# Count matrix of a graph kernel: windows of four nodes with two fixed batches each, instead of windows of eight with a loop over pairs

### What does this kernel compute?

```python
dst = minimum((12500 * uniform(400000) ** 2.0).astype(int32), 99999); sort edges by dst
# layer 0: Gaussian weights of the edge attributes, three kernels
gauss = exp(sum(-0.5 * diff * diff / (EPS + sigma ** 2), axis=-1))
msg = einsum('eko,ek->eo', (x[src] @ g).reshape(E, K, 64), gauss)
aggr = segment_sum(msg, dst) / maximum(cnt, 1) + x @ root_w + bias
x = layernorm(x + silu(aggr + x))
# layer 1: two SAGE convolutions on the same edges
def sage(h, W_self, W_neigh, b):
    return h @ W_self + (segment_sum(h[src], dst) / maximum(deg, 1)) @ W_neigh + b
x = layernorm(x + sage(relu(sage(x, ...)), ...))
```

### What does the change do?

Windows are four nodes wide, so that a window's counts and its column of row totals (396 columns) fill one bank, and two windows make a unit. Each window takes exactly two batches, in straight-line code with buffers fixed when the kernel is built; the matmul of the first batch starts the accumulation, so the zeroing matmuls are gone. Windows with more than two batches stand on a list of the tile, made in the prologue. After the units of a tile VectorE waits for their evictions, goes through the list (at least one entry, a dummy if the list is empty), lets TensorE count the rest in a bank of its own through a single buffer, and adds it to the stage; then it takes the maximum of the totals, and only then is the tile stored. The tables come from histograms by one-hots and a few matmuls in place of the 64 comparisons. The rare planes are built per tile in the stage buffer and stored in pieces of seven rows of 128 nodes. TensorE now sums the first chunk of the next tile before the list.

```diff
-W = 8
+W = 4
+NU = JW // 2
+RU = 4
-HP = HB + 1
+HP = NT + 1
 # ScalarE, eviction
-                        act.wait_ge(a_win, 2 * JW * i + (s * JW + j + 1))
-                        act.copy(stage[:, s, :, j * W:(j + 1) * W].rearrange("p (b h) n -> p b h n", b=2),
-                                 pw[j % 2][:, :, 0:CW].rearrange("p b (h n) -> p b h n", n=W)).then_inc(a_evac, 1)
+                        act.wait_ge(a_used, 2 * NU * i + (s * NU + j + RU + 1))
+                        act.copy(stage[:, s, :, j * 2 * W:(j + 1) * 2 * W].rearrange("p h (w n) -> p w h n", w=2),
+                                 pw[j % 2][:, :, 0:CW].rearrange("p w (h n) -> p w h n", n=W)).then_inc(a_evac, 1)
 # TensorE
-            def window(bank, many, pair_sem, used_sem, left, right, after):
-                for h in range(2):
-                    t = pe.matmul(pb[bank + h][:, 0:1], zero[:, 0:P], zero[:, 0:1], start=True, stop=False, skip_group_check=True)
-                t.then_inc(after, 1)
-                with pe.Fori(0, many, 1):
-                    q = pe.snap(pr, min_val=1, max_val=1 << 24)
-                    r = q % RP
-                    pe.wait_ge(pair_sem, q)
-                    for b in range(2):
-                        for h in range(2):
-                            t = pe.matmul(pb[bank + h][:, 0:CW], left(r, b), right(r, b, h), start=False, stop=False,
-                                          skip_group_check=True)
-                    t.then_inc(used_sem, 1)
-                    pe.reg_add(pr, pr, 1)
+            def rest(many):
+                pe.wait_ge(x_add, pe.snap(xk, min_val=1, max_val=1 << 24))
+                pe.matmul(pb[5][:, 0:1], zero[:, 0:P], zero[:, 0:1], start=True, stop=False, skip_group_check=True)
+                with pe.Fori(0, many, 1):
+                    q = pe.snap(xr, min_val=1, max_val=1 << 24)
+                    for h in range(2):
+                        pe.wait_ge(x_rdy, q + h)
+                        pe.matmul(pb[5][:, 0:CW], xlo[:, h, :], xcomp[:, h, :], start=False, stop=False,
+                                  skip_group_check=True).then_inc(x_used, 1)
+                    pe.reg_add(xr, xr, 2)
+                pe.reg_add(xk, xk, 1)
+            def unit(t, n):
+                g = t * NU + (n + 1)
+                pe.wait_ge(a_evac, g)
+                pe.wait_ge(a_pair, g)
+                for w in range(2):
+                    for b in range(2):
+                        ins = pe.matmul(pw[n % 2][:, w, 0:CW], lo1h[:, n % RU, w, b, :], comp[:, n % RU, w, b, :],
+                                        start=(b == 0), stop=(b == 1))
+                        if n % (NU // U) == 0 and w == 0 and b == 0:
+                            ins.then_inc(a_chunk, 1)
+                ins.then_inc(a_used, 1)
+            def tile_counts(t, s, last):
+                for u in range(U):
+                    if u:
+                        chunk(t, s, u)
+                    for n in range(u * NU // U, (u + 1) * NU // U):
+                        unit(t, n)
+                pe.reg_mov(extra, words[0])
+                if not last:
+                    chunk(t + 1, 1 - s, 0)
+                with pe.Fori(0, pe.snap(extra, min_val=1, max_val=JW), 1) as e:
+                    pe.load([xw], tab[0:1, s, bass.ds(e * 2 + T_X, 1)])
+                    v = pe.snap(xw, min_val=JW, max_val=(1 << 24) - 1)
+                    rest(pe.snap(v // JW, min_val=1, max_val=NB // 2))
 # VectorE, one tile
-                        with dve.Fori(0, np_, 1) as c:
-                            q = dve.snap(pr, min_val=1, max_val=1 << 24)
-                            par = q % RP
-                            dve.wait_ge(a_used, q)
-...
-                                ins = ones_of(par, h, b + h, wbase[:, s, j:j + 1])
-                            ins.then_inc(a_pair, 1)
-                            dve.reg_add(pr, pr, 1)
+                    for n in range(u * NU // U, (u + 1) * NU // U):
+                        dve.wait_ge(a_used, 2 * NU * i + (s * NU + n + 1))
+                        for w in range(2):
+...
+                            for h in range(2):
+                                ins = ones_of(lo1h[:, n % RU, w, h, :], comp[:, n % RU, w, h, :], b0 + h,
+                                              wbase[:, s, 2 * n + w:2 * n + w + 1])
+                        ins.then_inc(a_pair, 1)
+                dve.wait_ge(a_evac, 2 * NU * i + (s * NU + NU + 2))
+                with dve.Fori(0, dve.snap(extra, min_val=1, max_val=JW), 1) as e:
+                    dve.load(xw, tab[0:1, s, bass.ds(e * 2 + T_X, 2)])
...
+                    rest_of(dve.snap(xw[1], min_val=0, max_val=NB), dve.snap(v // JW, min_val=1, max_val=NB // 2),
+                            wbase[:, s, bass.ds(j, 1)])
+                    counts = stage[:, s, :, bass.ds(j * W, W)]
+                    V.tensor_tensor(counts, pb[5][:, 0:CW].rearrange("p (h n) -> p h n", n=W), counts, ALU.add).then_inc(x_add, 1)
+                    dve.reg_add(xk, xk, 1)
+            def rest_of(b0, many, base):
+                with dve.Fori(0, many, 1) as c:
+                    q = dve.snap(xr, min_val=1, max_val=1 << 24)
...
+                    for h in range(2):
+                        dve.wait_ge(x_used, q + h)
+                        ones_of(xlo[:, h, :], xcomp[:, h, :], b + h, base).then_inc(x_rdy, 1)
+                    dve.reg_add(xr, xr, 2)
+                dve.wait_ge(x_used, dve.snap(xr, min_val=1, max_val=1 << 24) + 1)
 # prologue
-                V.tensor_scalar(cmp[n % 2], iw[0:NT, :], wf[0:NT, c, k:k + 1], None, ALU.is_gt if c == 0 else ALU.is_ge).then_inc(s_cmp, 1)
+                V.tensor_tensor(hit_t, iota[0:NT, None, 0:NT].broadcast_to([NT, KB, NT]),
+                                wf[0:NT, c, :, None].broadcast_to([NT, KB, NT]), ALU.is_equal)
 # queue: store of a tile, store of the rare planes
+                sp.wait_ge(a_bnd, t + (base + 1))
-                for h in range(2):
-                    sp.dma_start(tile_of(count[part][0], t)[:, :, h * HB:(h + 1) * HB, :],
-                                 stage[:, s, None, h * HP:h * HP + HB, :]).then_inc(a_st[s], 16)
+                sp.dma_start(tile_of(count[part][0], t), stage[:, s, None, 0:NT, :]).then_inc(a_st[s], 16)
-                                count[part][1 + k].rearrange("t p h (j n) -> p t j h n", n=W)[:, bass.ds(v // JW, 1), bass.ds(v % JW, 1), :, :],
-                                digit[part][k].rearrange("p (h n) -> p h n", n=W)[:, None, None, :, :]).then_inc(f_st[part], 16)
+                                tile_of(count[part][1 + k], v)[:, :, bass.ds(pc * (NT // PIECES), NT // PIECES), :],
+                                stage[:, k, None, bass.ds(pc * (NT // PIECES), NT // PIECES), :]).then_inc(f_st[part], 16)
```

More of the change, by code:

```diff
@@ L96, in gnn_kernel @@
         dst_nat = rE[0:NT, o_dst:o_dst + GE]
[L97 to L100, removed]
+        hit_t = rE[0:NT, o_dst:o_dst + KB * NT].rearrange("p (k t) -> p k t", t=NT)
+        hit_j = rE[0:NT, o_dst + KB * NT:o_dst + KB * NT + KB * JW].rearrange("p (k j) -> p k j", j=JW)
+        sel = rE[0:NT, o_dst:o_dst + JW * JW].rearrange("p (e j) -> p e j", j=JW)
+        sel2 = rE[0:NT, o_dst + JW * JW:o_dst + 2 * JW * JW].rearrange("p (e j) -> p e j", j=JW)
+        o = o_dst + KB * (NT + JW)
+        tabf, rank = rE[:, o:o + TW_], rE[:, o + TW_:o + TW_ + JW]
+        o += TW_ + JW
+        hist = rE[:, o:o + 2 * JW].rearrange("p (c j) -> p c j", c=2)
+        tb = rE[:, o + 2 * JW:o + 8 * JW].rearrange("p (k j) -> p k j", j=JW)
+        o += 8 * JW
+        wj = rE[:, o:o + 2 * KB].bitcast(I32).rearrange("p (c k) -> p c k", c=2)
+        wg = rE[:, o + 2 * KB:o + 4 * KB].rearrange("p (c k) -> p c k", c=2)
+        assert o + 4 * KB <= 12928
         dst_col = gcol[:, 0:NB]
@@ L111, in gnn_kernel @@
         f0 = rE[:, 0:GW // 2].bitcast(BF16)
-        r1 = rE[:, 400:400 + GW]
-        digit = [[rE[:, o:o + GW // 2].bitcast(BF16) for o in (1200 + 800 * k, 1600 + 800 * k)] for k in range(len(PARTS))]
+        r1 = rE[:, 200:200 + GW]
         cat = gcol[:, 0:2 * P].rearrange("p (s c) -> p s c", s=2)
@@ L312, in _ @@
             sp.dma_start(w2[D:2 * D, :], w_neigh2).then_inc(s_wt, 16)
[L315 to L324, removed]
+            sp.wait_ge(s_tabw, 1)
+            sp.dma_start(tab_d, tabw[0:NT, :]).then_inc(s_tabs, 16)
+            sp.dma_start(win_d, winw[0:NT, :]).then_inc(s_tabs, 16)
             for k in range(K):
@@ L364, in _ @@
                         after(part, n - 2 + s, s, True)
-            sp.wait_ge(s_cfg, 3)
+            sp.wait_ge(s_cfg, 5)
             planes = sp.value_load(cfg[0:1, 2:3], min_val=1, max_val=3)
+            pieces = sp.value_load(cfg[0:1, 4:5], min_val=1, max_val=PIECES)
             fixed = sp.alloc_register("fixed")
-            sp.reg_mov(fixed, 2)
+            sp.reg_mov(fixed, 1)
+            sent = [sp.alloc_register(f"sent{part}") for part in range(len(PARTS))]
```

(167 more changed lines are left out.)

283 lines of the change are left out of this document (110 added, 173 removed).

### Where does the old version spend its time?

One profiled execution on the slowest core, in us unless ns is written; L12 is line 12 of the kernel. 1 busy time (PEld: TensorE's weight loads), 2 busy tenths in 40 slices (PEclk: granted clock), 3 DMA queues, 4 the chain that ended last, 5 costly groups with the idle time before them and its releaser, 6 DMA issues.

```text
span 10320.5 us, 189824 instructions
## 1 busy us (share of the span) xinstructions
PE 6610.6 (64%) x43147; PEld 4857.8 (47%) x43147; DVE 4992.4 (48%) x15028; ACT 3723.4 (36%) x11389; POOL 3084.3 (30%) x3147
## 2 busy tenths in 40 slices
PE   3566665665656566565555555555566336999999
PEld 1233333333333344343343444434444136999999
DVE  5876665565555555455445444444444313222222
ACT  3123344444444444454544445545445010000000
POOL 2122333343333443444444444444443000000000
PEclk6988877887777777777777777777777557999999
DMA  2011111111111112121212122122122445999999
GB/s 58 19 34 48 37 50 51 64 52 51 52 51 63 53 53 65 53 66 53 65 54 66 53 66 66 54 66 64 55 65 63 16 12 197 382 381 371 385 386 354
DMA packets 381749, 1082.29 MB, mean 105 GB/s; under 512 B 255048, under 2 KB 255048, under 8 KB 305225
## 3 DMA queue, kind: packets, MB, share of 16 engines
q1 hardware_dynamic: 266168, 968.39, 26.1%
q0 software_dynamic: 100352, 102.96, 5.4%
q10 hardware_dynamic: 14902, 8.11, 0.4%
HBM read 751.65 MB, written 327.56 MB: 105 GB/s over the span
## 4 chain that ended last, share of the span: by engine, by line
PE 36%; issue 18%; DVEq 16%; DVE 13%; another core or an unknown queue 8%; ACT 6%; DMA 2%; SPq 0%; ACTq 0%
PE pw L768 15%; PE pw L653 10%; PE pw L688 7%; DVE rE L970 5%; DVEq L966 5%; ACT rE L498 5%; DVE rE L966 3%; DVEq L986 3%; DVEq L970 2%; DVEq L1026 2%; DVEq L1034 2%; ACT rB L529 1%; DVE rE L1005 1%; PE pw L739 1%
## 5 line engine op out<-in xcount | busy, mean ns | idle before, releaser
L454 POOL DMA_INDIRECT rE<-in_x,idx x3136 | 3080.1, 982 | 4847.7 <-DMA idx<-idx_d 2016.9
L653 PE MATMUL pw<-rE 128*128 (+1 forms) x10780 | 2800.8, 394 | 1431.2 <-DVE rE L970 712.0
L529 ACT CAST rB<-pw 128x800 bf16<-128x800 f32 x1568 | 1289.3, 823 | 4248.4 <-remote 1780.1
L970 DVE TENSOR_SCALAR rE<-iperm,gcol,wbase 128x784 f16 x5300 | 2590.3, 489 | 229.4 <-issue 220.8
L966 DVE TENSOR_SCALAR rE<-iota_h,locol 128x128 f16 (+1 forms) x5390 | 1394.2, 259 | 1991.5 <-issue 1094.2
L498 ACT ACTIVATE rE<-rE,cols 128x64 f32<-128x64 f32 x9408 | 2329.9, 337 | 10.5 <-DMA tab<-tab_d 9.1
L688 PE MATMUL pw<-rE 128*128 128x193 f32 x7824 | 1817.2, 397 | 766.1 <-DVE rA L963 403.3
L653 PEld LDWEIGHTS pw<-rE 128*128 (+1 forms) x10780 | 1096.0, 105 | 2530.2 <-issue 2091.9
L688 PEld LDWEIGHTS pw<-rE 128*128 128x128 f32 x7824 | 1664.8, 238 | 864.7 <-DVE rE L1005 482.3
L645 PE MATMUL pw<-zero 128*128 128x1 bf16 x3144 | 320.8, 171 | 1102.3 <-ACT rB L529 828.3
L645 PEld LDWEIGHTS pw<-zero 128*128 128x128 bf16 x3144 | 278.3, 107 | 1516.0 <-ACT rB L529 1000.0
(11 more groups left out here) (177 smaller groups left out, 1710.3 us busy)
## 6 DMA issues: line engine op xcount, KB each, us to landing
rA<-count SPq DMA_DIRECT2D x392, 1568.0 KB, 8.4
count<-rB SPq DMA_DIRECT2D x196, 1568.0 KB, 7.5
rE<-in_x,idx POOLq DMA_INDIRECT x3136
cols<-cols_d SPq DMA_DIRECT2D x98, 64.0 KB
cols_d<-rA SPq DMA_DIRECT2D x3, 1568.0 KB, 7.0
rA<-in_edge_attr ACTq DMA_DIRECT2D x1, 4608.0 KB
out<-gcol ACTq DMA_DIRECT2D x97, 32.0 KB, 5.8
rE<-in_x SPq DMA_DIRECT2D x24, 128.0 KB, 2.2
```

What stands on the lines that cost most here:

```text
L454: pool.indirect_dma_start(out=gath[:, s, u * CB + b, :], out_offset=None, in_=x, in_offset=bass.IndirectOffsetOnAxis(ap=idx[:, s, u * CB + ...
L529: act.copy(stage[:, s, :, j * W:(j + 1) * W].rearrange("p (b h) n -> p b h n", b=2), pw[j % 2][:, :, 0:CW].rearrange("p b (h n) -> p b h n ...
L653: t = pe.matmul(pb[bank + h][:, 0:CW], left(r, b), right(r, b, h), start=False, stop=False, skip_group_check=True)
L970: return V.tensor_scalar(out.rearrange("p (h c) -> p h c", h=2)[:, :, 0:HB * W], iperm[:].rearrange("p (h c) -> p h c", h=2), gcol[:, bass ...
```

### How long did it take before?

| | |
|---|---|
| median of three runs | 10,323.54 us |
| profiled execution, its own time | 10,322.31 us |
| its span in the trace | 10,320.5 us |
| PE, PEld busy | 64%, 47% of the span |
| DVE, ACT, POOL busy | 48%, 36%, 30% |
| instructions: PE, DVE | 43,147 and 15,028 |
| DMA packets, of them under 512 B | 381,749 and 255,048 |

### Faster or slower?

Run time went up by 4.9%.

The changed kernel takes 10,837.69 us (median of eight runs, 10,805.75 to 10,858.06), against 10,327.88 us (median of eight runs) of the kernel before: a ratio of 1.0494, 95% interval 1.0477 to 1.0510.

The account below looks back on a forecast made before the run. The prediction held the tile bound by hand-offs and loop control, not one engine's work. About -850 us from the tiles, -120 from the rare planes and -30 from the tables summed to -1,000 us: 9,320 us, range 8,600 to 10,150.

Parts of the forecast that it names:

- the tail's size: List at each tile's end: last eviction, at least one pair through one buffer, an addition; taken as 5 us.
- 1,200 batches on the lists: Counting: estimated from the distribution of dst, beside 6,272 fixed batches, 7,500 in all.
- Straight-line code was to save 14 us a tile: Counting path per tile: 12 us of 76 from issue and sequencer time, 2 us from the matmul part.
- The step that failed: Counting path: straight-line code takes 40% of issue and sequencer time, 12 us of 76 per tile.
- the lighter tables: Table building: lighter tables save perhaps 30 us.
- estimated 120: Rare planes' 16-byte pieces, 134 us of the chain from 8170 to 8350 us: nearly all goes, -120 us.
- VectorE's one-hots grew as foreseen: VectorE in counting: 7,500 batches at about 350 ns per one-hot cost 4,580 us against 3,985.
- TensorE's count matmuls fell: TensorE in counting: one matmul per batch, most zeroing gone; at 260 ns each, 2,801 to about 1,950 us.
- The rival that the prediction named: Tile path: issue follows instructions, not loops; 12 us stay, VectorE's 600 us and tails add; about 10,900 us; slower 0.11.
- VectorE's extra 600 us: Rival's term: VectorE's added one-hot work, 4,580 us against 3,985, lands on the path.
- 9 us in 98 tiles: Net gain per tile after straight-line savings and the 5 us tail; about -850 us in all.

### Why was the prediction wrong?

The prediction was a gain of 1,000 us (9,320 us); the kernel became 510 us slower, 10,838 us. The main cause is the list. With the pass over the list left out the kernel took 0.876 of the time of the kernel before, with it 1.049: the list costs about 1,790 us, more than everything else gained (some 1,280 us).

- **The failed step is the tail's size.** The prediction put a serial tail of 5 us on the path of each tile, 490 us in all: the last eviction, one pair, one addition. It had itself estimated 1,200 batches on the lists (the trace has 1,232), but charged them only to TensorE's and VectorE's busy time. They are 462 entries at 3.27 us, one after the other, at the end of a tile when ScalarE and POOL have almost nothing left to do, and 154 further pairs of batches at 1.38 us: together 1,720 us by the trace's times. Half of the edges fall into the lowest quarter of the nodes, so the first 18 tiles have up to 32 entries each. With the lists the 18th store is issued at 2,878 us, before the change at 2,129, without lists at 1,457 (on a chip that took 2,160 to this store with the old counting).
- **The price of a pass with one entry was near, the tail around it was not.** With each list cut to one entry the kernel took 9,620 us, 476 us more than without the pass: 4.9 us a tile. Both runs keep the wait for the last eviction, which the 5 us were to hold too, and the maximum before the store. From the last eviction to the store a late tile takes 8.0 us in the changed kernel and 3.0 without the pass, where it took 0.3 before.
- **Why the list costs more than the loop it replaces.** A crowded window used to be one more turn of a loop, some 1.4 us for a pair of batches of eight nodes, beside the work of the other engines. Now each four-node window with a third batch pays the 3.27 us alone: 0.57 addition, 0.84 for loading and unpacking the entry, 1.06 for four one-hots, 0.80 waiting for TensorE. The Trainium skill's page "Runtime: NRT & Kernel Launch", section "Instruction fetch mechanics", puts a register load at about 200 ns a register; the trace shows more, 526 ns for VectorE's two registers of an entry and 302 ns for TensorE's one.
- **Straight-line code was to save 14 us a tile, and did not in the late tiles.** Against the old counting on the same chip (the kernel before with nothing but the rare planes' stores changed) the changed kernel without its list saves 10.2 us a tile in tiles 19 to 48 (2,398 to 2,092 us) but only 1.4 in a late one (tiles 49 to 96: 73.0 to 71.6). In all the 98th store came 1,082 us earlier (8,157 to 7,075), 703 of them in the first 18 tiles, where that run counts far less; 14 us in 98 tiles would be 1,372. The step that failed took 40% of the issue and sequencer time as the price of loops, from a chain of waits over 80 us. Over 6000 to 8000 us the chain before and after the change is

```profile
by line: issue 21.3%; another core or an unknown queue 15.9%; PE pw L688 13.9%; ACT rE L498 12.4%; PE pw L653 9.0%; DVEq L966 4.0%; DVEq L986 3.4%; DVE rE L970 3.3%; ACT rB L529 2.7%; DVE rE L966 2.3%; DVEq L1026 1.8%; DVEq L970 1.5%; DVE r
```

```profile
by line: another core or an unknown queue 21.3%; issue 19.8%; PE pw L693 10.3%; ACT rE L508 9.4%; DVE rE L1040 8.5%; PE pw L705 7.1%; DVE rE L1039 6.8%; DVEq L1040 2.3%; DVEq L1057 2.2%; ACT rB L538 2.0%; DVE rE L1084 1.5%; DVEq L1039 1.3%;
```

Issue went from 21.3% to 19.8% only. VectorE's sequencer, all its lines together, went from about 15% to 11%, but its one-hots from 5.6% to 15.3% and the unknown queue from 15.9% to 21.3%. When the indexed gathers were replaced by plain transfers, the late tiles fell from 74.9 to 52.3 us with the lists, and to 50.6 us with the old loops (from 73.0); so some 22 us of a late tile belonged to the gathers, in both kernels. More than half of the unknown queue (236 of 426 us here, after the change) is ScalarE waiting for TensorE's signals, which come late while the gathers run (in a late tile 17.8 us of ScalarE's idle time, none with plain transfers; more in the last section). Even then straight-line code without lists (46.9 us) gained only 3.7 us: issue was 9.7 us of a tile's chain, against 9.0 with loops, and VectorE was 83% busy, against 62%, with its one-hots at 29.9% of the chain against 3.7%, since the 64 fixed batches of a tile are more than the 38 that the loops had there on average. The Trainium skill, page "Runtime: NRT & Kernel Launch", section "Instruction fetch mechanics", calls runtime control flow expensive, because a taken branch can break the prefetch of code; in these tiles issue time did not fall when the loops went, and no run here separates code fetch from the rest.

- **What was right.** The list has 1,232 batches, dummies and halves of pairs that hold nothing for their window included (estimated 1,200), the lighter tables started the counting 34 us earlier (first one-hot at 260 us, before 294; estimated 30), and with only the rare planes' stores changed the kernel before became 125 us faster, ratio 0.9875 (estimated 120). VectorE's one-hots grew as foreseen, but by 930 us and not by 600. TensorE's count matmuls fell, but to 2,391 us and not to 1,950: 316 ns of busy time each in place of the 260 taken over from before, at a mean granted clock of 0.72 where it had been 0.80.
- **The rival that the prediction named came near in time (10,900 us) by luck.** It had the issue time stay, which in the late tiles it mostly did, VectorE's extra 600 us on the path, and 5 us tails; it did not see the long lists. Its own terms, set against the time before, add up to some 11,070 us. Two slips of the forecast matter less: a tile from 6000 to 8000 us took 70.7 us and not 76, and 9 us in 98 tiles are 882 us and not 850. Without lists the straight-line part was faster than the old counting in both later stretches, and in the first 18 tiles, where it counts less, by a third (1,457 us against 2,160 to the 18th store, on one chip).

Not tried: a list whose entries overlap each other or the next tile's units. How much of the 1,790 us is its place in the program, and how much the work itself, is known only from the timeline of an entry; what TensorE's lower clock adds there (0.52 in a crowded tile's list, 0.82 in that tile before) was not parted either. What in the gathers holds the other engines up (POOL's own instructions, descriptors, small packets, or their landing) is open too, since the plain transfers changed all of them.

### What carries over to other kernels?

When the common case is made fixed and the rest is put on a list, count the rest by entries and price an entry as a serial chain (load, unpack, work, handshake, addition), not as busy time: here 616 pairs in 462 entries undid everything that the fixed part won. Look at the distribution: a tail of a single entry in 75 tiles was 108 us in a crowded one. And before control flow is removed to win back issue time, see what else runs in those stretches, and read the shares over many tiles; here it was a gather, and then VectorE's own one-hots.

### What did the runs show of the hardware?

With the eight indexed gathers of a chunk replaced by one plain transfer of the same bytes, VectorE's steps of 0.6 to 0.8 us, from the start of one instruction (its sequencer's included) to the next, fell from about 10 to about 1 us a tile, the packets of POOL's queue from 100,352 to 31,360, and a late tile became 22 us shorter. Neither VectorE nor TensorE reads the gathered rows directly; ScalarE does, and TensorE takes what ScalarE made of them. In the trace of the changed kernel, about nine in ten of the microseconds with such steps held gather packets, of the others about half. In the same stretches ScalarE stood before an eviction, in one case 16.7 us, though the trace puts the end of the matmuls that it evicts, which is modelled, 13 us earlier:

```profile
6099.26 0.84 PE L705 MATMUL pw<-rE 128*128 128x396 f16 x4
...
6113.63 0.82 ACT L538 CAST rB<-pw 128x792 bf16<-128x792 f32 x1 [16.72 <-remote]
```

The semaphore update that TensorE sends with these matmuls is in the trace at 6113.61 us, just before ScalarE starts: TensorE's signal was late, not ScalarE. In tiles 49 to 96 of the changed kernel 184 of the 768 evictions started on a signal that came more than 2 us after the modelled end of its matmul, and ScalarE stood idle for them 17.8 us a tile; with the plain transfers there was not one. Whether the matmul itself or only its signal was held up, the trace does not tell. The chain calls this wait an unknown queue, 27.5% of it from 6000 to 6160 us in the changed kernel, and not among its named shares once the gathers were plain:

```profile
by line: another core or an unknown queue 27.5%; ACT rE L508 16.1%; issue 13.5%; PE pw L693 10.8%; DVE rE L1040 6.9%; PE pw L705 6.6%; DVE rE L1039 5.4%; DVEq L1057 2.3%; ACT rB L538 2.0%; DVEq L1040 2.0%; DVEq L1039 1.1%; DVE rE L1084 1.0%
```

```profile
by line: PE pw L690 19.2%; issue 18.6%; ACT rE L505 15.1%; DVE rE L1037 11.3%; PE pw L702 10.5%; DVE rE L1036 9.4%; ACT rB L535 4.2%; DVEq L1054 2.2%; DVE rA L1033 1.1%; DVEq L1037 1.0%; DVEq L1036 1.0%; DVEq L1062 0.9%; DVE rE L1081 0.9%; 
```
